# Two transformer layers with experts on one core: choice on logits, ternary weights made in layer one and kept in memory, low parts on two engines

## The edit

- The top two are chosen by comparing logits and no longer softmax scores; the softmax weights follow later, in the second attention pass of the next batch (`WEIGH_AT`). Ranks are computed once for the first three batches and once for the last.
- The ternary weights are made in three parts, one in the second attention pass of each of the first three batches (`TERN_AT`), stored in DRAM (`tern_kept`) and loaded back in one transfer. Before, they were made from `traw` in four quarters in the expert stage.
- The low parts of the experts' weights (`unit_l`) are made by VectorE (five) and GpSimd (three), at other places of the order.
- The squares of the hidden blocks in layer two are made by ScalarE instead of GpSimd, into two buffers.
- Gathered rows are combined tile by tile instead of all firsts and then all seconds.

```diff
+UNITS_POOL = (1, 3, 5)
-PLACES = dict(w2=32, start=1, qkv=1, rope=4, split0=6, split1=5, qt=(2, 5, 7), p1=(1, 3, 6, 9),
+PLACES = dict(w2=32, start=1, qkv=1, rope=4, split0=6, split1=3, qt=(2, 5, 7), p1=(1, 3, 6, 9),
-SENT_AT = {4 + (i * 17) // 10: i for i in range(TOP * NT * EARLY)}
+SENT_AT = {2 + (i * 18) // 10: i for i in range(TOP * NT * EARLY)}
+TERN_AT = {0: ("tern", 0), 2: ("tern", 1), 4: ("tern", 2), 14: ("tern", 3), 18: ("tern", 4), 25: ("tern", 5)}
+WEIGH_AT = {7: ("sel", 0), 30: ("wt", 0), 32: ("wt", 1), 36: ("wt", 2)}
+TERN_GROUPS = [range(0, 22), range(22, 43), range(43, 2 * NG)]
...
         if n in P2_LAST[AV_LAG:]:
             body.append(("av", P2_LAST.index(n) - AV_LAG))
+        body += [table[n] for table in (TERN_AT, WEIGH_AT) if n in table]
     experts(PLACES["av"])
     body += [("av", s) for s in range(HQ - AV_LAG, HQ)]
-    body += [("mw", e) for e in (0, 1)]
+    body += [("mw", e) for e in range(3)]
     experts(PLACES["ot"])
     for t in range(NT):
         body.append(("ot", t))
-    body += [("mw", e) for e in (2, 3)]
-    experts(PLACES["ao"])
+    body += [("ml", e) for e in (0, 1)]
+    body += [("mw", e) for e in range(3, 6)]
+    experts(1)
+    body += [("mw", e) for e in range(6, NE)]
+    body += [("ml", e) for e in (2, 3, 4)]
+    experts(PLACES["ao"] - 1)
     body += [("ao", k) for k in range(DK)]
-    body.append(("mw", 4))
+    body += [("ml", e) for e in (5, 6)]
     experts(PLACES["wo"])
+    body.append(("ml", 7))
     body += [("wo", t) for t in range(NT // 2)]
-    body += [("mw", e) for e in (5, 6, 7)]
...
-TERN_AT = {0: ("tb", "wq"), 1: ("ab",), 2: ("sg", "t1", "t2"), 3: ("t3", "t4")}
...
-        if 4 <= i < 4 + 4 * B:
-            stage += [(name, (i - 4) // 4) for name in TERN_AT[i % 4]]
-        if 20 <= i < 24:
-            stage.append(("tt", i - 20))
+        if 4 <= i < 4 + B:
+            stage.append(("wq", i - 4))
+        if 10 <= i < 14:
+            stage.append(("tt", i - 10))
...
+        def dve_choose(eng, b, link):
...
+            mine = glog[:, tiles, :].rearrange("p t (i o) -> p t i o", o=1).to_broadcast(wide)
+            other = glog[:, tiles, :].rearrange("p t (o j) -> p t o j", o=1).to_broadcast(wide)
...
+        def dve_ternary(eng, c, part, link):
...
+            if part == 0:
+                eng.wait_ge(tern_in, 16 * (c + 1))
+                link(eng.tensor_copy(tern_w[:, 0:n * GROUP], tern_raw[:, 0:n * GROUP]))
+            elif part == 1:
+                link(eng.tensor_reduce(tern_sum[:, 0:n], w, AX.X, ALU.add, apply_absolute_value=True))
+                link(eng.tensor_scalar(tern_scale[:, 0:n], tern_sum[:, 0:n], 1.0 / GROUP, 1e-8, ALU.mult, ALU.max))
+                link(eng.tensor_scalar(tern_edge[:, 0:n], tern_scale[:, 0:n], TERN_EDGE, None, ALU.mult))
+            elif part == 2:
+                eng.tensor_tensor(high, w, each(tern_edge), ALU.is_gt)
+            elif part == 3:
+                link(eng.scalar_tensor_tensor(out=neg, in0=w, scalar=-1.0, in1=each(tern_edge), op0=ALU.mult,
+                                              op1=ALU.is_gt))
+            elif part == 4:
+                link(eng.tensor_tensor(w, high, neg, ALU.subtract))
+            elif part == 5:
+                eng.tensor_tensor(w, w, each(tern_scale), ALU.mult).then_inc(tern_ready, 1)
...
                 if n == 0:
-                    eng.wait_ge(unit_lo, NE)
+                    eng.wait_ge(unit_lo["dve"], NE - len(UNITS_POOL))
+                    eng.wait_ge(unit_lo["pool"], len(UNITS_POOL))
...
         def dve_combine(eng, b, link):
-            for k in range(TOP):
-                for t in range(NT):
-                    i, n = gather_place(b, TOP * t + k), NT * b + t
...
-                link(ins)
+            for i in range(TOP * NT):
+                t, k = divmod(i, TOP)
...
+                link(eng.scalar_tensor_tensor(out=acc[:, n, :], in0=gath[:, place, :], scalar=wsel[:, k, n:n + 1],
+                                              in1=acc[:, n, :], op0=ALU.mult, op1=ALU.add))
...
                 place_negm(b)
+                if not last:
+                    sp.wait_ge(tern_ready, b + 1)
+                    sp.dma_start(tern_kept[:, mine], tern_w[:, 0:GROUP * len(groups)]).then_inc(tern_out, 16)
...
-            sp.dma_start(traw[:, :, :, :].rearrange("p a g c -> p (a g c)"), w_tern).then_inc(l2_in, 16)
+            sp.wait_ge(tern_out, 16 * len(TERN_GROUPS))
+            sp.dma_start(tb[:, :, :, :].rearrange("p a g c -> p (a g c)"), tern_kept).then_inc(tern_back, 16)
...
                         act.activation(hh[k % KEEP][:, :], ht[k % KEEP][:, :], ACT.Copy).then_inc(h_hi, 1)
+                        if k == 0:
+                            act.wait_ge(sums_full, b)
+                        else:
+                            act.wait_ge(h2_added, HB * b + k)
+                        act.activation((h2[k % 2] if k > 0 else h2sum)[:, :], ht[k % KEEP][:, :], ACT.Square)\
+                           .then_inc(h_sq, 1)
...
-                    pool.tensor_tensor(h2[:, :], block, block, ALU.mult).then_inc(h_sq, 1)
-                    pool.wait_ge(h_sq, HB * b + c + 1 + KEEP)
-                    pool.tensor_tensor(h2sum[:, :], h2sum[:, :], h2[:, :], ALU.add).then_inc(h2_added, 1)
+                    pool.wait_ge(h_sq, HB * b + c + 1 + KEEP)
+                    if c > 0:
+                        pool.wait_ge(h2_added, HB * b + c + 1)
+                        pool.tensor_tensor(h2sum[:, :], h2sum[:, :], h2[c % 2][:, :], ALU.add).then_inc(h2_added, 1)
...
                     elif name == "rope":
                         wait_done(pool, RING1, 0, b, ("qkv", NT - 1))
+                        if b > 0:
+                            pool.wait_ge(tern_out, 16 * b)
...
-                        pe.wait_ge(tern_ready, B + 1)
+                        pe.wait_ge(tern_back, 16)
```

More of the change, by code:

```diff
@@ L305, in build @@
         wa_l = mem("wa_l", [P, DK, QKV], FR, att)
-        rq = mem("rq", [P, NT, QK], F32, att)
-        rt = [mem(f"rt{i}", [P, NT, QK // 2], F32, att) for i in range(2)]
+        turned = mem("turned", [P, 2 * NT * QK], F32, att)
         ks = mem("ks", [P, NT, HKV, PARTS, HD], BF16, att)
@@ L329, in build @@
         qs = union[:, 0:NT * PARTS * D // 2].bitcast(BF16).rearrange("p (t h s c) -> p t h s c", t=NT, h=HQ, s=PARTS)
+        rq = turned[:, 0:NT * QK].rearrange("p (t c) -> p t c", t=NT)
+        rt = [turned[:, (2 + i) * NT * QK // 2:(3 + i) * NT * QK // 2].rearrange("p (t c) -> p t c", t=NT)
+              for i in range(2)]
         q_rot = rq[:, :, 0:D].rearrange("p t (h c) -> p t h c", c=HD)
@@ L369, in build @@
         hl = [mem(f"hl{i}", [P, L], FR, acts) for i in range(KEEP)]
-        h2 = mem("h2", [P, L], F32, acts)
+        h2 = [mem(f"h2{i}", [P, L], F32, acts) for i in range(2)]
         h2sum = mem("h2sum", [P, L], F32, acts)
@@ L389, in flat @@
             return t[:, :, :].rearrange("p k c -> p (k c)")
[L391 to L395, removed]
+        wide = GROUP * len(TERN_GROUPS[0])
+        tern_raw = turned[:, 0:wide]
+        tern_w = turned[:, wide:wide + wide // 2].bitcast(BF16)
+        tern_n = turned[:, 0:wide // 2].bitcast(BF16)
+        small_t = turned[:, 2368:2368 + 3 * len(TERN_GROUPS[0])]
+        tern_sum, tern_edge, tern_scale = (small_t[:, i * 22:(i + 1) * 22] for i in range(3))
+        tern_scale = tern_scale[:, 0:11].bitcast(BF16)
+        assert wide * 3 // 2 <= 2112 and len(TERN_GROUPS[0]) == 22
         bp2 = hid_t[0][:, D:2 * D]
@@ L407, in build @@
         scratch = flat(x1)
+        compared = [turned[:, 2112 + i * 128:2240 + i * 128].bitcast(BF16) for i in range(2)]
+        compared_late = [scratch[:, i * 128:(i + 1) * 128].bitcast(BF16) for i in range(2)]
+        tern_kept = nc.dram_tensor("tern_kept", (P, 2 * NG * GROUP), BF16, kind="Internal").ap()
         x_sort, y_sort = ([nc.dram_tensor(f"{name}{g}", (n * P, D), F32, kind="Internal").ap()
@@ L699, in pe_consts, with dve_consts @@
                .then_inc(consts_full, 1)
[L701 to L714, removed]
+        def dve_consts(eng, part, link):
+            if part == 0:
+                eng.wait_ge(const_in, 48)
+                eng.tensor_scalar(tri_b[:, :], mask_f, -1.0, None, ALU.is_lt)
+                eng.memset(ones_b[:, :], 1.0)
+                eng.memset(before[:, :, :], 0.0)
+                for k in range(DK):
+                    ins = eng.tensor_copy(scratch[:, D + k * P:D + (k + 1) * P],
+                                          mnw_s[:, k:k + 1].to_broadcast([P, P]))
+                ins.then_inc(consts_ready, 1)
+            else:
+                eng.wait_ge(consts_full, 1)
+                eng.tensor_copy(mnw_b[:, :], OACC[:, 0:D])
+                link(eng.tensor_copy(jth[:, :], OACC[:, D:D + BLOCKS]))
+                link(eng.tensor_scalar(thr[:, :], jth[:, 0:GROUPS[0][1]], float(P), None, ALU.mult))
+                eng.sem_inc(rank_out, 1)
         def pe_hm(eng, b, k):
```

(66 more changed lines are left out.)

175 lines of the change are left out of this document (63 added, 112 removed).

## What the kernel has to compute

```python
x = L0_attn_x                                   # [4, 512, 256], f32
xn = layernorm(x)
# layer one: attention block with its own experts (top 2 of 8), and a second expert FFN (top 3 of 7, one shared)
x = x + L0_attn(xn, ...) + L0_ffn(xn, ...)
xn = layernorm(x)
# layer two: linear attention, and an FFN with ternary weights
x = x + L1_attn(xn, ...) + L1_ffn(xn, W_fc, W_proj)

# inside L0_attn, after causal attention with 16 query and 4 key heads:
gate_logits = hm @ gate_w                       # hm = rmsnorm of the attention's result
scores = softmax(gate_logits)
top_scores, top_idx = top_k(scores, 2)
top_scores = top_scores / sum(top_scores)
g = silu(einsum('td,edi->tei', hm, w1)); u = einsum('td,edi->tei', hm, w3)
moe_out = sum(selected((g * u) @ w2, top_idx) * top_scores)

def ternary_weight(w):                          # group of 64 weights
    wg = w.astype(bf16).reshape(-1, 64)
    scale = clip(mean(abs(wg)), 1e-8, None)
    return clip(round(wg / scale), -1, 1) * scale

# inside L1_ffn:
h = square(relu(x @ ternary_weight(W_fc).T))    # 1024 wide
hn = h * rsqrt(mean(square(h)) + eps)
out = hn @ ternary_weight(W_proj).T
```

## Where the time went without the edit

| What | Before |
|---|---|
| Median of three runs | 867.45 us |
| Profiled execution, its own time | 868.03 us |
| Its span in the profile | 866.3 us |
| Mean granted TensorE clock | 0.948 |
| Busy, of the span | TensorE 745.3 us (86%), VectorE 552.1 (64%), ScalarE 385.2 (44%), GpSimd 381.6 (44%) |
| Chain that ended last, by engine | TensorE 55%, VectorE 16%, GpSimd 14%, issue 8%, ScalarE 5% |
| Bytes moved, mean rate | 46.26 MB, 53 GB/s |

### One profiled run, no edit

How to read it: one execution, slowest core, us unless ns; L and a number is a source line. 1 busy time by engine, 2 the same in 40 slices (tenths; PEclk the granted TensorE clock), 3 DMA queues, 4 the chain that set the end, 5 groups by cost and what they waited for, 6 DMA issues and landing times.

```text
span 866.3 us, 14062 instructions
## 1 busy us (share of the span) xinstructions
PE 745.3 (86%) x5137; PEld 594.6 (69%) x5137; DVE 552.1 (64%) x1154; ACT 385.2 (44%) x720; POOL 381.6 (44%) x337
## 2 busy tenths in 40 slices
PE   4779999988998989998989898965878969887996
PEld 2568763877783777874578776365777857676886
DVE  7665970567891466793366895044666568797946
ACT  4325148435228535326645313843556624333432
POOL 6343134244134252233352485452041549595856
PEclk9989999989999999999999999986799969999998
DMA  5901010001001000101000422005254521111000
GB/s 179 327 1 38 1 39 1 2 0 38 1 1 40 2 0 1 38 1 39 1 1 2 147 92 94 1 27 196 86 169 139 165 67 37 37 37 37 1 25 26
DMA packets 31333, 46.26 MB, mean 53 GB/s; under 512 B 3553, under 2 KB 26657, under 8 KB 31009
## 3 DMA queue, kind: packets, MB, share of 16 engines
q1 hardware_dynamic: 27184, 36.08, 12.5%
q0 software_dynamic: 3072, 8.39, 3.2%
q10 hardware_dynamic: 1008, 0.88, 0.3%
HBM read 26.27 MB, written 18.87 MB: 52 GB/s over the span
## 4 chain that ended last, share of the span: by engine, by line
PE 55%; DVE 16%; POOL 14%; issue 8%; ACT 5%; DMA 1%; POOLq 0%; SPq 0%; DVEq 0%; ACTq 0%
PE PS L533 34%; PE PS L1847 5%; PE PS L1835 3%; PE PS L1814 3%; POOL union L1027 3%; POOL x_sort L885 3%; POOL h2sum L1522 2%; POOL h L1520 2%; POOL unit_l L1222 2%; PE PS L1812 1%; DVE hid_t L624 1%; PE PS L1799 1%; POOL hid_l L629 1%; PE PS L1976 1%; DVE rt L1572 1%
## 5 line engine op out<-in xcount | busy, mean ns | idle before, releaser
L629 POOL TENSOR_TENSOR hid_l<-hid_t,hid_h 128x512 fp32r<-128x512 f32 x64 | 85.7, 1341 | 219.0 <-ACT hid_h L619 218.9
L533 PE MATMUL PS<-xTh,Wh 128*128 128x512 f32 x256 | 113.4, 443 | 4.3 <-ACT hid_t L613 4.0
L1610 DVE TENSOR_REDUCE mx<-PS 128x1 f32<-128x384 f32 (+3 forms) x176 | 102.6, 635 | 6.4 <-PE PS L1814 5.4
L533 PE MATMUL PS<-xTh,Wl 128*128 128x512 f32 x256 | 103.2, 403 | 0.0
L533 PE MATMUL PS<-xTl,Wh 128*128 128x512 f32 x256 | 103.1, 403 | 0.0
L619 ACT ACTIVATE hid_h<-hid_t 128x512 fp32r<-128x512 f32 x64 | 40.3, 630 | 110.4 <-DVE hid_t L624 110.4
L613 ACT ACTIVATE hid_t<-PS 128x512 f32<-128x512 f32 x64 | 38.1, 595 | 114.6 <-PE PS L533 114.6
L624 DVE TENSOR_TENSOR hid_t<-hid_t,PS 128x512 f32<-128x512 f32 x64 | 43.9, 687 | 65.4 <-PE PS L533 64.8
L533 PE MATMUL PS<-Wh,hid_h 128*128 128x256 f32 x256 | 79.8, 312 | 4.9 <-POOL hid_l L629 4.9
L533 PE MATMUL PS<-Wl,hid_h 128*128 128x256 f32 x256 | 74.8, 292 | 0.0
L533 PE MATMUL PS<-Wh,hid_l 128*128 128x256 f32 x256 | 74.6, 291 | 0.0
(11 more groups left out here) (315 smaller groups left out, 2049.3 us busy)
## 6 DMA issues: line engine op xcount, KB each, us to landing
wraw<-w_ffn_dram SPq DMA_DIRECT2D x8, 768.0 KB, 4.5
wraw<-x_sort SPq DMA_DIRECT2D x24, 256.0 KB, 3.1
y_sort<-oTs SPq DMA_DIRECT2D x24, 256.0 KB, 2.2
x_sort<-oTs SPq DMA_DIRECT2D x1, 4096.0 KB, 15.5
unit_raw<-w_moe_dram SPq DMA_DIRECT2D x1, 3072.0 KB, 10.3
acc<-x_dram SPq DMA_DIRECT2D x4, 512.0 KB, 7.1
x_sort<-oTs SPq DMA_DIRECT2D x1, 2048.0 KB, 21.8
traw<-w_tern_dram SPq DMA_DIRECT2D x1, 2048.0 KB, 9.4
```

The lines of the kernel that those rows point to most:

```text
L533: ins = eng.matmul(psum, lhs, rhs, start=first and n == 0, stop=last and n == 3 * len(pairs) - 1)
L629: eng.tensor_tensor(hid_l[n % 2][m][:, :], hid_t[h % 2][:, :], hid_h[n % 2][m][:, :].bitcast(F32), ALU.subtract).then_inc(XS["lo_done"], 1)
L1610: emptied(dve.tensor_reduce(mx[:, t, h:h + len(heads)], bank[:, 0:len(heads) * w].rearrange("p (j q) -> p j q", q=w), AX.X, ALU.max), RING ...
```

## Timing with the edit

The kernel now needs 3.0% less time.

| Kernel | Median | Range |
|---|---|---|
| before | 868.01 us | 866.38 to 872.64 |
| after | 842.5 us | 840.96 to 845.64 |

The ratio is 0.9702, with a 95% interval of 0.9656 to 0.9749: 25.5 us less. The profiled execution took 845.64 us, its span is 843.9 us.

A forecast was written before the change was run, and what follows sets the result against it. TensorE was taken to bound most of the kernel, with three stretches bound elsewhere, two of them by GpSimd's work. The terms summed as 867.5 - 8 - 5 - 10 + 3 - 1 = 846.5 us, predicted as 847, range 835 to 861.

The forecast's parts named there:

- The choice on logits: Routing in layer one: choosing on logits shortens a chain that TensorE mostly covers, 1 us gained.
- Low parts on two engines: Between layer one's last batch and the expert stage: five of eight subtractions go to VectorE, 8 of 13.5 us off the path.
- Ternary work out of the expert stage: Expert stage: 5 us gained, with missing gaps and better clock; second passes of three batches: 1 us lost each, 3 in all.
- the copies that the prediction named: Attention-output copies in three second passes, which TensorE awaits; ternary passes cost 1 us a batch, at worst 10, giving about 877.
- Layer two: Squares leave busy GpSimd: about 5 us in the second batch, 2 in each other three, something from finer combine; put at 10.

## Looking back

### Why the prediction was right in its total and wrong in its parts

The kernel took 842.5 us where 847 had been forecast, inside the range of 835 to 861. But the total came out by errors that cancel, which is luck: the parts forecast at 8, 5 and 10 us gained and 3 lost, 20 us net, gave together with two moved expert slots 0.8 us on top of the routing, and the routing, of which only the choice was priced, at 1 us, gave the other 25.

The main cause of the result is the routing part: choice on logits, softmax weights put off to the next batch's second pass, and the order of work around them. Made alone, with every expert slot left in its place, it took the kernel from 868.3 to 843.3 us, 25.0 us where the whole change measured 25.5; with two slots moved, as in the whole change, from 867.6 to 845.9. About half of it is order: TensorE's one wait of 5.7 us for the routing's constants went, and its wait for the low part of the transposed tokens fell from 3.5 us to 0.7 in each of three batches. The other half is the choice with its late weights. It took some twenty small operations out of VectorE's queue, in front of and between the copies of kT and qT, and an exponential out of ScalarE's, between SiLUs that TensorE needs.

- **The choice on logits, forecast at 1 us.** This is the step that failed. The prediction said that it "shortens a chain that TensorE mostly covers", on the ground that TensorE bounds most of layer one. It was busy for 78.2 of the 86.2 us from the rotation to the second pass, and the other 8 us were not looked at. With only the order of work changed and the constants spread, which the prediction did not price at all, the kernel took 856.8 us (12.4 less); with the choice, the late weights and the ranks once per group added to that and no slot moved, 843.3 us (13.5 less again, or 12.6 with each measured against the kernel before beside it). Of the 14.0 us that the three batches lost by this last step between the rotation and the second pass, TensorE's waits for VectorE's copy of kT are 3.5, its waits for ScalarE behind two table loads of 1.28 us a batch are 5.5, and 6.9 are less busy time of TensorE, at a granted clock 0.02 higher. These shares are read from single traces; they were not tested one by one.
- **The two moved expert slots, not forecast at all.** Moved alone they made the kernel slower, 877.4 us against 869.2, because they had covered the wait for VectorE in the batches: that for the copies of kT grew from 2.1 to 5.8 us in batch two. With the shorter choice beside them the kernel took 845.9 us with the slots moved and 843.3 without, and the runs overlap.
- **Low parts on two engines, forecast at 8 us.** Alone they gave 3.5 us (864.0 against 867.6). The mechanism was right, the `unit_l` pieces left the chain, but the size was off: 13.5 us of pieces in the chain is not 13.5 us of waiting, and a new wait of 4.4 us, for a low part on VectorE, took their place.
- **Ternary work out of the expert stage, forecast at 5 us gain and 3 us cost.** Both signs were right. Alone the stage gained 9.5 us and layer one lost 10.3, so that the kernel took 869.1 us against 867.6, and the cost came by GpSimd's masks and the granted clock and not by the copies that the prediction named. In the whole change it was worth about 7 us: without it the kernel took 849.8 us. The terms were mis-sized, and the cost depends on what else is done.
- **Layer two, forecast at 10 us** (its own terms, 5 us and three times 2, make 11). The prediction took GpSimd's 31.7 busy us of 42 for the bound. With the squares on ScalarE and the gathered rows combined tile by tile, and nothing else changed, GpSimd did 78 us instead of 118 and the kernel took 866.8 us against 867.6, within the error. TensorE had waited for the sum of squares for only 2.8 us in the whole layer, and for the hidden blocks' low parts for 8.7; the latter grew to 10.7 when the former went. TensorE's waits in the kernel before would have said this beforehand; the busy shares and the chain of waits, which ran along GpSimd for some 71 of the 169 us of layer two, more than along any other engine, said the opposite.

The parts alone (21.6, 3.5, -1.5 and 0.8 us) add up to 24.4 us, close to the measured 25.5, but not because they are independent: the ternary part changed its worth from -1.5 to about 7 beside the others. The routing alone took 845.9 us where all but the ternary part took 849.8, so the low parts or layer two may cost something beside the new routing; which of them was not tried. And since the routing with no slot moved took 843.3 us, the runs do not show that the other parts of the change were worth making.

### What to carry to other kernels

Look at the queue of each helper engine in the order in which it runs, and ask which small operation stands before a copy that the main engine needs. Taking a routing chain that "TensorE covers" off that point of three batches gave 13.5 us here. Its some twenty VectorE operations, most of 0.2 to 0.4 us, were one part of it (3.5 us of TensorE's waits); its one exponential, which made ScalarE load two tables of 1.28 us between SiLUs, was another (5.5 us).

A long run of one engine in the chain of waits does not show that it is the bound. Check it with the waits of the main engine: how many microseconds did it wait for that engine's result? For the squares the answer was 2.8 us, not 10.

Work moved to an idle engine in an idle stretch is not free: the ternary passes took 9.5 us out of one stage and put 10.3 into another. Measure each part also against the best kernel so far and not only against the first one: the ternary part was worth -1.5 us alone and about 7 beside the others. And filler placed to cover a wait (here the expert slots) must not be moved before the wait is gone.

### What the runs showed of the hardware

A two-input VectorE operation can take over a microsecond longer than its size asks for while GpSimd runs a subtraction. In the kernel before, L776 (256 elements a partition) took 1.40 us where L775, of the same size, took 0.42. Both read two operands, but L775 started just before this instruction of GpSimd and L776 while it was running; L776 ended 0.28 us behind it:

```profile
206.92 1.54 POOL L629 TENSOR_TENSOR hid_l<-hid_t,hid_h 128x512 fp32r<-128x512 f32 x1 [4.84 <-ACT hid_h L619]
...
214.63 1.27 POOL L629 TENSOR_TENSOR hid_l<-hid_t,hid_h 128x512 fp32r<-128x512 f32 x1 [2.31 <-ACT hid_h L619]
```

L791, with only 32 elements, took 1.30 us beside the second of them and ended with it, and 0.19 us when GpSimd was idle. The Trainium skill, "SBUF — State Buffer", section "SBUF: two separate sides", says that VectorE operations with two SBUF inputs and GpSimd operations that read SBUF share a port pair that one of them holds for the whole instruction. The traces agree in L791, which cost the whole 1.27 us of the GpSimd instruction, and in the other direction in the GpSimd mask of 0.63 us that took 2.01 us beside a VectorE pass of 1.94 us (with the ternary part alone). How much of the 13.5 us of the choice came from such waits is open, since no run took them away alone.

ScalarE pays for each change between exponential and SiLU: the trace has an ACT_TABLE_LOAD of 1.28 us before the first instruction of the other kind. The kernel before has 14 of them in layer one after the first rotation, the kernel with the weights put off has 8.

The granted clock changes by whole percents on equal work. In the kernel with the routing alone, the second pass of the first batch (376 products) took 52.65 us at 1.00, and that of the second, also 376 products and 3.6 us more of small VectorE work, took 55.15 at 0.94:

```profile
120.25:172.90 52.65, 50.47 (x376) 33.55 (x375) 18.99 (x36) 33.52 (x73) 19.36 (x23) 1.00 0.03 12
...
250.90:306.05 55.15, 52.91 (x376) 33.79 (x375) 22.62 (x55) 33.82 (x74) 19.42 (x23) 0.94 0.03 11
```

In the kernel with the slots not moved the second pass has 357 products; there the clock stayed at 1.00 and the pass took 50.1 us. What made the clock fall there was not found.
